# A two-layer graph network on one core: straight code instead of loops, node work in four parts, and a message's first rest made from PSUM

## What was changed

All loops of TensorE, ScalarE and VectorE in `layer0`, and those of TensorE, ScalarE, VectorE and GpSimd in `layer1`, are written out; GpSimd's loop over the gathers and SyncE's loops of `layer1` stay. `prepare`, `nodes` and `finish` work in four parts of 12, 12, 12 and 13 node tiles; in `prepare` the sampled ids are counted ahead of the norms, and the ids of the first two blocks are loaded there. In `layer0` the one-hot tiles have two buffers, the 35 matmuls that place a window come in one go in the middle of the next window's ranking (the last window's own ones right after its ranking), and the first rest of a message is made from PSUM; the PSUM buffer is free again after this instruction and no longer after the relu. In `nodes` ScalarE, no longer VectorE, keeps the float copy of q, k and v.

```diff
+PARTS = [(0, 12), (12, 24), (24, 36), (36, NT)]
-PAIR = 12 * PER
+PAIR = 2 * PER
...
 def prepare
...
+            for c, (a, e) in enumerate(PARTS):
+                whole = min(e, NT - 1)
+                sp.dma_start(t["x"][:, a:whole, :], x[a * P:whole * P, :].rearrange("(t p) f -> p t f", p=P)).then_inc(s_x[c], 16)
+                if c == 0:
+                    sp.dma_start(si[:, :], sampled).then_inc(s_s, 16)
...
+            for m in range(2):
+                sp.dma_start(t["block_ids"][m][:, :], src[P * WT * m:P * WT * (m + 1)].rearrange("(p k) -> p k", k=WT)).then_inc(t["ids_in"][m], 16)
...
-            layer_norm(v, link, t["x"], t["h"], sq, st, s_h, s_sqrt, 1)
-            v.tensor_scalar(t["h"][:, 0:NT, :], t["h"][:, 0:NT, :], 0.0, None, ALU.max).then_inc(s_h, 1)
...
+            for c, (a, e) in enumerate(PARTS):
+                v.wait_ge(s_x[c], 32 if e == NT else 16)
+                layer_norm(v, link, t["x"], t["h"], sq, st, s_h, s_sqrt, c + 1, a, e)
+                v.tensor_scalar(t["h"][:, a:e, :], t["h"][:, a:e, :], 0.0, None, ALU.max).then_inc(s_h, 1)
...
 def layer0, TensorE
...
                 for c in range(NC):
                     a, m = at_chunk[c], RC[c]
+                    if c == 2 and not first:
+                        placing(n - 1, 1 - s)
...
-                    pe.wait_ge(s_rl, n * NGR + (g - 1))
+                    pe.wait_ge(s_r1, n * NGR + (g - 1))
...
             def window(n, s, half):
                 bring(n, s)
+                if isinstance(n, int) and n == NT - 1:
+                    placing(n, s)
                 for g in range(NGR):
                     sums(n, s, half, g)
                     if g:
-                        placing(n, g - 1)
                         add(n, g - 1)
-                placing(n, NGR - 1)
                 add(n, NGR - 1)
...
-            for n in range(3):
+            for n in range(NT):
                 window(n, n % 2, n // 2)
-            with pe.Fori(0, (NT - 3) // 2) as o:
-                window(o * 2 + 3, 1, o + 1)
-                window(o * 2 + 4, 0, o + 2)
...
 def layer0, VectorE
...
-                v.tensor_tensor(to[:, 0:m, 1, 0:F], to[:, 0:m, 0, 0:F], top[:, 0:m, 0, 0:F], ALU.subtract).then_inc(s_r1, 1)
+                v.scalar_tensor_tensor(to[:, 0:m, 1, 0:F], pre[(s + g) % 2][:, 0:m * F].rearrange("p (t f) -> p t f", f=F), 0.0, top[:, 0:m, 0, 0:F],
+                                       ALU.max, ALU.subtract).then_inc(s_r1, 1)
...
 def nodes, VectorE
...
+            average(0)
+            norms(0, lambda k: None)
+            for c in range(1, len(PARTS)):
+                first = pairs[c - 1][0]
+
+                def pair_before(k):
+                    rest_of(first + k)
+                    if k:
+                        low_of(first + k - 1)
+
+                average(c)
+                norms(c, pair_before)
+                low_of(first + 5)
...
 def layer1, TensorE (ScalarE, GpSimd and VectorE alike)
...
-            with pe.Fori(0, TURNS) as o:
+            for o in range(TURNS):
...
 def finish
...
+            for c, (a, e) in enumerate(PARTS):
+                whole = min(e, NT - 1)
+                sp.wait_ge(s_done, c + 1)
+                sp.dma_start(out[a * P:whole * P, :].rearrange("(t p) f -> p t f", p=P), t["x"][:, a:whole, :]).then_inc(s_o, 16)
```

More of the change, by code:

```diff
@@ L41 @@
 MW = F + 2
-assert sum(RC) == WT and NT % 2 == 1 and sum(BLOCKS) == ET
+assert sum(RC) == WT and NT % 2 == 1 and [e for a, e in PARTS[:-1]] == [3 * QT, 6 * QT, 9 * QT] and BLOCKS[1] == WT and sum(BLOCKS) == ET
 def last_block(n):
@@ L117, in gnn @@
         t["sum"] = t["out"][:, :, 0:MW]
-        prepare(nc, t, x, sampled, w1, b1, w2, b2, gamma, beta, wq, wk, wv, atable)
+        t["block_ids"] = [sb(f"block_ids{n}", [P, WT], I32) for n in range(2)]
+        t["ids_in"] = [keep.enter_context(nc.semaphore(f"block_ids_in{n}")) for n in range(2)]
+        prepare(nc, t, x, src, sampled, w1, b1, w2, b2, gamma, beta, wq, wk, wv, atable)
         layer0(nc, t, src, dst, edge, atable, a_rows, id_rows)
@@ L302, in layer0 @@
         eT = [sb(f"edges_turned{n}", [P, WIN]) for n in range(2)]
-        block_ids = [sb(f"block_ids{n}", [P, WT], I32) for n in range(2)]
+        block_ids, s_bi = t["block_ids"], t["ids_in"]
         GB = [sb(f"gathered{n}", [P, WT * F]) for n in range(2)]
@@ L314, in layer0 @@
         bins = sb("bin_of", [P, WT], BF16)
-        OH = sb("bin_onehots", [P, WT, NT], BF16)
-        OHv = sb("bin_places", [P, WT, 2, NT], BF16)
+        OH = [sb(f"bin_onehots{n}", [P, WT, NT], BF16) for n in range(2)]
+        OHv = [sb(f"bin_places{n}", [P, WT, 2, NT], BF16) for n in range(2)]
         low = sb("lowest", [P, WT])
@@ L320, in layer0 @@
         rank = sb("rank", [P, WT])
-        RK = sb("rank_onehots", [P, WT, P], BF16)
+        RK = [sb(f"rank_onehots{n}", [P, WT, P], BF16) for n in range(2)]
         cnt = sb("earlier_tiles", [WT, NT], BF16)
@@ L449, in window @@
                 counts(n)
+                if not (isinstance(n, int) and n == 0):
+                    placed(n - 1)
+                if isinstance(n, int) and n == NT - 1:
+                    placed(n)
                 for g in range(NGR):
                     relu(n, s, g)
-                placed(n)
-            for n in range(3):
+            for n in range(NT):
                 window(n, n % 2)
-            with act.Fori(0, (NT - 3) // 2) as o:
-                window(o * 2 + 3, 1)
-                window(o * 2 + 4, 0)
             act.wait_ge(s_pl_out, 32 * NT)
@@ L468, in bring @@
                 for k in range(WT):
-                    last = pe.matmul(pcnt[:, :], later[:, WT - 1 - k:2 * WT - 1 - k], OH[:, k, :], start=(k == 0), stop=(k == WT - 1))
+                    last = pe.matmul(pcnt[:, :], later[:, WT - 1 - k:2 * WT - 1 - k], OH[s][:, k, :], start=(k == 0), stop=(k == WT - 1))
                 last.then_inc(s_cnt, 1)
@@ L482, in bring, with placing @@
                     last.then_inc(s_rk, 1)
[L484 to L493, removed]
+            def placing(n, s):
+                pe.wait_ge(s_rdy, n + 1)
+                if not (isinstance(n, int) and n == 0):
+                    pe.wait_ge(s_row, n)
+                for k in range(WT):
+                    last = pe.matmul(ppl[:, :], OHv[s][:, k, :, :].rearrange("p c n -> p (c n)"), RK[s][:, k, :], start=(k == 0), stop=(k == WT - 1))
+                last.then_inc(s_pl, 1)
             def sums(n, s, half, g):
@@ L559, in decode, with onehots @@
                 linked(v.tensor_tensor(bins[:, :], hi[:, 0, :], out_of[:, :], ALU.add), n, 2)
-            def onehots(n):
-                if not (isinstance(n, int) and n == 0):
-                    v.wait_ge(s_pl, n)
+            def onehots(n, s):
+                if not (isinstance(n, int) and n < 2):
+                    v.wait_ge(s_pl, n - 1)
                 for a, m in PIECES:
-                    last = v.tensor_tensor(OH[:, a:a + m, :], wide(bins[:, a:a + m], m, NT), tall(t["rowb"][:, 0:NT], m, NT), ALU.is_equal)
+                    last = v.tensor_tensor(OH[s][:, a:a + m, :], wide(bins[:, a:a + m], m, NT), tall(t["rowb"][:, 0:NT], m, NT), ALU.is_equal)
                 last.then_inc(s_oh, 1)
@@ L627, in _ @@
             last.then_inc(s_c, 1)
-            for n in range(3):
+            for n in range(NT):
                 window(n, n % 2, n // 2)
-            with v.Fori(0, (NT - 3) // 2) as o:
-                window(o * 2 + 3, 1, o + 1)
-                window(o * 2 + 4, 0, o + 2)
 def steps_beyond(eng, t, layer):
@@ L773, in nodes @@
         mT = sb("sums_turned", [F + 1, 2, QT * P])
-        hT = sb("h_turned2", [F, 2, QT * P])
+        hT = sb("h_turned2", [F, 2, 2 * P])
         rest = sb("rest2", [P, 2, 2, 3 * F])
-        ptr = [pb(f"turned2_{i}", [P, QT * P]) for i in range(2)]
+        ptr = [pb(f"turned2_{i}", [F + 1, QT * P]) for i in range(2)]
+        pht = [pb(f"h_turned_up{i}", [F, 2 * P]) for i in range(2)]
         pm = [pb(f"times_w2_{i}", [P, QT * F]) for i in range(2)]
@@ new lines, in turn, with times @@
+            def turn(g):
+                if g >= 2:
+                    pe.wait_ge(s_mT, g - 1)
+                for k in range(wide(g)):
+                    last = pe.transpose(ptr[g % 2][:, k * P:k * P + P], t["sum"][:, QT * g + k + 1, 0:F + 1], t["idf"][:, :])
+                last.then_inc(s_tr, 1)
+            def times(g):
+                pe.wait_ge(s_mT, g + 1)
+                if g >= 2:
+                    pe.wait_ge(s_y, g - 1)
+                for k in range(wide(g)):
+                    last = pe.matmul(pm[g % 2][:, k * F:k * F + F], mT[:, g % 2, k * P:k * P + P], t["w2"][:, :], start=True, stop=True)
+                last.then_inc(s_pm, 1)
@@ new lines, in turn_h, with project @@
+            def turn_h(g):
+                if g >= 2:
+                    pe.wait_ge(s_hT, g - 1)
+                for k in range(pair(g)):
```

(122 more changed lines are left out.)

240 lines of the change are left out of this document (106 added, 134 removed).

## The program it belongs to

```python
h = jnp.maximum(_layernorm(x, axis=-1), 0.0)
# layer 0
z = jnp.concatenate([h[src], edge_feat], axis=-1)
m = jax.nn.relu(z @ W1 + b1) @ W2 + b2
msum = jax.ops.segment_sum(m, dst, num_segments=n_nodes)
h_new = msum / jnp.maximum(deg, 1.0)[:, None]
x = x + gamma * layernorm(h_new + h) + beta
h = jnp.maximum(_layernorm(x, axis=-1), 0.0)
# layer 1, rows = src, cols = dst
q, k, v = (h[rows] @ qTrans), (h[cols] @ kTrans), (h[cols] @ vTrans)   # 4 heads of 16
expAtt = jnp.exp(jnp.clip(jnp.einsum('ehd,ehd->eh', q, k), -10.0, 10.0))
att = expAtt / (segment_sum(expAtt, rows)[rows] + 1e-08)
x = x + segment_sum(att[:, :, None] * v, rows)
```

## The kernel as it stood

| | before |
|---|---|
| median of 3 runs | 3619.58 us (3619.12 to 3622.77) |
| profiled execution, its own time | 3623.79 us |
| span of the profile | 3622.0 us, 80596 instructions |
| TensorE matmul busy | 2361.1 us, 65% |
| VectorE busy | 2691.1 us, 74% |
| ScalarE busy | 818.5 us, 23% |
| GpSimd busy | 2326.7 us, 64% |
| instructions' own DMA queues | 2.77 MB and 0.75 MB |

### One profiled run, no edit

The page is one execution under the profiler, slowest core; times in us unless marked ns, Lnnn a source line. Parts: engine busy times, 40 slices in busy tenths (PEclk is TensorE's granted clock), DMA queues, the critical chain, the costliest instruction groups (busy, mean ns, idle before and its releaser), DMA issues. The chain is left out here.

```text
span 3622.0 us, 80596 instructions
## 1 busy us (share of the span) xinstructions
PE 2361.1 (65%) x28686; PEld 1969.6 (54%) x28686; DVE 2691.1 (74%) x7882; ACT 818.5 (23%) x2133; POOL 2326.7 (64%) x2318
## 2 busy tenths in 40 slices
PE   4246665555556666555566666568888888888885
PEld 3134444434344444434444545368878887888884
DVE  5347776666667777666777774788988988889996
ACT  1001111101011111110111111234444444444442
POOL 1777777777777777777777750046656665666664
PEclk9867666666667676666666775589999999999998
DMA  3356555555556555555655550034434444444432
GB/s 71 91 142 153 131 129 128 129 128 129 129 136 151 137 129 129 129 128 128 154 141 129 131 133 1 0 116 142 141 130 143 141 142 131 141 141 143 142 135 86
DMA packets 174896, 451.90 MB, mean 125 GB/s; under 512 B 78204, under 2 KB 86172, under 8 KB 156460
## 3 DMA queue, kind: packets, MB, share of 16 engines
q1 hardware_dynamic: 116552, 393.72, 37.5%
q0 software_dynamic: 51712, 53.25, 7.4%
q10 hardware_dynamic: 6372, 1.41, 0.2%
HBM read 383.50 MB, written 64.73 MB: 124 GB/s over the span
## 5 line engine op out<-in xcount | busy, mean ns | idle before, releaser
L406 POOL DMA_INDIRECT gathered<-a_table,block_ids x1612 | 1586.0, 984 | 560.0 <-issue 491.3
L1064 POOL TENSOR_TENSOR messages<-messages 128x476 f32<-128x476 f32 x343 | 336.7, 982 | 564.8 <-DVE messages L1109 564.8
L597 DVE TENSOR_TENSOR messages<-messages 128x256 f32<-128x256 f32 (+1 forms) x441 | 184.3, 418 | 499.6 <-ACT messages L446 487.1
L445 ACT ACTIVATE messages<-before_relu 128x256 f32<-128x256 f32 (+1 forms) x441 | 167.6, 380 | 1529.0 <-PE before_relu L505 1526.9
L505 PE MATMUL before_relu<-rows_of_a,identity_f 128*128 128x256 f32 (+1 forms) x882 | 322.9, 454 | 258.8 <-DMA rows_of_a<-a_rows_by_edge 258.8
L988 PE MATMUL kv_up<-qkv_parts,gathers 128*128 128x128 bf16 x7203 | 461.5, 220 | 0.0
L1067 POOL TENSOR_TENSOR messages<-messages 128x476 f32<-128x476 f32 x343 | 398.9, 1163 | 62.1 <-POOL messages L1064 62.1
L988 PEld LDWEIGHTS kv_up<-qkv_parts,gathers 128*128 128x128 bf16 x7203 | 410.7, 98 | 0.0
L1025 ACT COPY scatter<-scatter_turned 128x896 bf16<-128x896 bf16 x343 | 310.9, 907 | 365.0 <-PE scatter_turned L975 365.0
L1084 DVE TENSOR_SCALAR gathers<-id_rows_spread,iota_part_from 128x1792 bf16<-128x1792 bf16 x343 | 384.8, 1122 | 4.6 <-DMA id_rows_spread<-id_rows 4.6
L997 PE MATMUL sums<-messages,scatter 128*128 128x204 bf16 x2401 | 278.1, 254 | 166.3 <-POOL messages L1067 166.3
(11 more groups left out here) (176 smaller groups left out, 3610.2 us busy)
## 6 DMA issues: line engine op xcount, KB each, us to landing
id_rows_spread<-id_rows SPq DMA_DIRECT2D x343, 448.0 KB, 3.6
edges_turned<-edge SPq DMA_DIRECT2D x196, 560.0 KB
rows_of_a<-a_rows_by_edge SPq DMA_DIRECT2D x49, 1120.0 KB
a_rows_by_edge<-gathered SPq DMA_DIRECT2D x44, 1120.0 KB, 4.3
gathered<-a_table,block_ids POOLq DMA_INDIRECT x1612
qkv_table<-qkv_parts SPq DMA_DIRECT2D x50, 144.0 KB, 3.5
a_rows_by_edge<-gathered SPq DMA_DIRECT2D x4, 576.0 KB, 2.8
a_table<-a_rows SPq DMA_DIRECT2D x13, 128.0 KB, 2.0
```

The lines of the kernel that those rows point to most:

```text
L406: pool.indirect_dma_start(GB[s][:, k * F:k * F + F], None, atable, bass.IndirectOffsetOnAxis(block_ids[s][:, k:k + 1], 0)).then_inc(s_gb[s ...
L1064: pool.tensor_tensor(m[:, :, 1, :], m[:, :, 0, :], top[:, :, 0, :], ALU.subtract).then_inc(s_r1, 1)
```

## Forecast, written ahead of the run

The prediction took GpSimd's row of 1612 gathers as layer 0's bound, untouched by the change. Savings of 16 + 10 + 45 + 12 + 5 = 88 us gave 3531 us, range 3500 to 3560 us.

## Measured

The edit saved 1.7% of the run time.

| | before | after |
|---|---|---|
| median of 3 runs | 3619.58 us | 3557.04 us (3556.58 to 3559.93) |
| ratio after to before | | 0.983, 95% interval 0.9811 to 0.985 |
| span of the profile | 3622.0 us | 3554.8 us |

The change takes 62.5 us off, 1.7%: faster, as forecast, inside the range of 3500 to 3560 us but near its upper end and not at 3531 us.

A forecast was written before the change was run, and what follows sets the result against it.

The forecast's parts named there:

- The five terms of the forecast, 88 us: Savings summed: gathers' start 16 us, layer 0 tail 10, node stage 45, layer 1 12, `finish` 5.
- The gathers set the pace of layer 0, so the code around them gains nothing: Layer 0: GpSimd's row of 1612 gathers is the bound; faster windows and straight code pay only where gathers are not awaited.
- The gathers start about 16 us earlier: Before layer 0: by parts TensorE first turns node tiles at about 18 us, not 33.03 us; about 16 us saved.
- The gathers take 1.288 us apiece whatever the change does: Layer 0: 1612 gathers start 1.288 us apiece, from 70.95 to 2147.24 us; nothing in the change takes one away.
- The last windows end 10 us sooner after the gathers: Layer 0 tail: placing moved out of the two last windows brings the last sum some 10 us sooner.
- The node stage saves 45 us: Node stage, 150 us: VectorE's waits for TensorE and ScalarE shrink as two phases interleave with the norms; 45 us saved.
- Straight code in layer 1 saves 12 us: Layer 1: straight code removes TensorE's waits at four loop ends, 12.7 us in all; 12 us saved.
- `finish` in parts saves 5 us: Finish: the store starts after one add of 3.43 us; four parts let it start earlier, 5 us saved.
- The strongest way to the other side: Both layers: fetching straight code stalls 98 windows and rows, 3.8 us each at most; about 3900 us; chance of slower 0.04.

## Review

### Why the prediction was right in its sign and range, and 26 us off in its size

The main cause of the 62.5 us that the change gained is that four stretches of the one chain through the kernel each became 12 to 18 us shorter. By the two profiles, whose spans differ by 67.2 us, layer 1 without its loops takes 18.0 us less, the norm in parts lets the first gather start 17.4 us sooner, the row of gathers takes 14.3 us less since VectorE holds up fewer of them, and the node stage in parts takes 12.3 us less.

That the time lies within the range of 3500 to 3560 us is in part luck. The five terms of the forecast, 88 us, gave 51.9 us between the profiles; 14.3 us came from the row of gathers, which was put at nothing. Without these the time would be some 3571 us, an estimate from the median and that row.

- **The gathers set the pace of layer 0, so the code around them gains nothing: right in its outcome for the kernel before, its reason only in part.** With the loops of layer 0 written out alone in the kernel before, the time stayed the same (ratio 1.0, 0.999 to 1.001): the windows became faster, and TensorE's last wait for gathered rows grew from 2.7 to 9.6 us. But the forecast took the gathers as the only limit, and the windows are one as well. From 1766.5 us on, the last eleven windows of the kernel before run at their own pace of 39 to 41 us. With the last gather 15.1 us sooner and the windows as before, the last window's sum came only 9.0 us sooner, as no window waited for gathered rows after 1740 us. Nor does the step hold for every loop: with loops around the changed windows the kernel took 3701.48 us, since VectorE stood for 9.5 and 4.1 us in every turn with nothing to wait for, and the windows fell behind the gathers.
- **The gathers start about 16 us earlier: right.** The norm in four parts lets TensorE turn the first node tiles at 16.89 us instead of 33.03 us, and the first gather starts 17.4 us sooner; nothing up to the last gather gives that back. The first gather of the kernel before waited last for the load of its block ids, that of the changed kernel did not; the parts and the early ids were not tried apart.
- **The gathers take 1.288 us apiece whatever the change does: wrong.** The step left out that VectorE can make a gather longer: the first rest of a message (the message minus its upper half) read two SBUF tiles before, and reads one and PSUM now. A gather's mean fell from 984 to 975 ns, and the row of 1612 took 14.3 us less. With this rest made from PSUM as the only change to the kernel before, the mean was 975 ns and the last gather started 15.1 us sooner; of the gathers that start within a first rest, none of 137 took over 1.03 us, where 46 of 118 had. With this rest alone put back to SBUF in the changed kernel these were 23 of 98, and the row took 2070.2 us, against 2057.1 to 2065.0 us in three runs with it from PSUM. So 5 to 17 us of the row belong to where the first rest reads. Less of it shows in the time: the rest from PSUM alone gains 6.5 us (ratio 0.9985, 0.9976 to 0.9995), as the old windows then run at their own pace at the end, and taken out of the changed kernel it costs 2.9 us, which is not clear of noise.
- **The last windows end 10 us sooner after the gathers: wrong in size, it was 1.2 us.** The forecast took the placing out of the last two windows. But it runs in the next window's ranking, and the last window has no next: its own 35 matmuls stand ahead of its sums. By the trace the last window takes 42.9 us from the sum before it to its own, and took 39.1 us before; what the window ahead of it gained (38.4 us instead of 40.8 us) was given back. No run tried another place for them, or the moved placing alone.
- **The node stage saves 45 us: right in its mechanism, mis-sized; it saved 12.3 us.** The forecast had no row for the 45 us; it is as much as all of VectorE's idle time in the stage. VectorE is busy for 104.8 us of 149.8 us before and for 102.2 us of 137.5 us after: 45.0 us of idle time became 35.4 us. In parts, TensorE's fixed order puts W2 products and turns of later parts ahead of the q, k, v that VectorE waits for, twice for 5.8 us. With nothing but that order changed, the wait for q, k, v fell from 16.2 to 6.0 us, the stage took 127.4 us, and the gain over the kernel before rose from 62.5 to 77.0 us, of which 10.1 us are the stage's, a part of them perhaps the clock's. The other 25 us of idle time were not tried.
- **Straight code in layer 1 saves 12 us: right in its mechanism, too small; it saved 18.0 us.** The sum counted TensorE's own waits, 12.7 us in all, and put them at four loop ends. They are four waits at two ends of turns, up to 3.8 us each and some 6.4 us to an end. VectorE stood there too, for up to 4.0 us, and the row of splits on GpSimd, which waits for VectorE, lost 8 us at each of the two, 15.9 us in all. With these loops back the stage took 1199.8 us again, against 1182.1 us, and 12.2 us of the gain in time were gone.
- **`finish` in parts saves 5 us: it saved 3.0 us.** What follows VectorE's last add takes 4.4 us instead of 9.9 us (from 3550.39 to 3554.8 us, and from 3612.08 to 3622.0 us before), since the earlier parts' stores have run by then (their last packet ends at 3550.3 us). But VectorE's own work of the stage takes 11.4 us in parts instead of 8.9 us, and the sum had left that out.
- **The strongest way to the other side, straight code that has to be fetched and stalls, did not come.** In the changed kernel no wait of 3 us or more without a releaser stands on TensorE or VectorE in the two layers' steady stretches; such stalls showed in the kernels with loops. The forecast's price for one, 3.8 us, was that of a single wait; an end of a turn cost 8 us in layer 1 and 13.6 us on VectorE around the changed windows.

### What to carry to other kernels

When a stage with idle time is cut into parts, count only the waits that the new order of each engine can really fill: follow the engine that feeds the busy one, instruction by instruction, past every buffer with two slots. When a row of GpSimd gathers sets the pace, look at what VectorE does beside the long ones: a change that takes none of them away can still shorten them. Then look how far off the next limit is: where the work behind the row is hardly faster than the row, a shorter row alone pays only in part. The cost of a loop's end has to be read from the pace of the stage across it, and for the very loop in question.

### What the runs showed of the hardware that was not expected

A VectorE instruction that reads two SBUF tiles holds up a gather that GpSimd issues beside it. Two gathers in the timeline of the kernel before with the two rests of one message (L597, L599), the second of them issued while a rest runs:

```profile
1030.69 0.95 POOL L406 DMA_INDIRECT gathered<-a_table,block_ids  x1 [0.30 <-issue]
...
1031.38 0.42 DVE L597 TENSOR_TENSOR messages<-messages 128x256 f32<-128x256 f32 x1 [0.82 <-ACT messages L446]
...
1031.84 0.43 DVE L599 TENSOR_TENSOR messages<-messages 128x256 f32<-128x256 f32 x1
...
1031.94 1.14 POOL L406 DMA_INDIRECT gathered<-a_table,block_ids  x1 [0.30 <-issue]
```

The gather that starts within the 0.43 us of the second rest takes 1.14 us. The one before it, already 0.69 us under way when the first rest starts, takes 0.95 us. From 300 to 2000 us of the kernel before, a gather that starts while VectorE stands idle never takes over 1.03 us (0 of 363), nor one that starts while VectorE reduces the ranks from PSUM (0 of 71); one that starts while VectorE makes `bin_places` from two SBUF tiles always does (92 of 92), and within the two rests 78 of 246 do. While VectorE compares one SBUF tile with a column (L571, L590) it is 13 of 410. With the first rest from PSUM in the same kernel, none of the 137 that start within it do. The Trainium skill, page "SBUF — State Buffer", section "SBUF: two separate sides", says that VectorE and GpSimd share one pair of ports as an exclusive lock, and that VectorE takes it also with two SBUF inputs, against a GpSimd instruction that reads SBUF. The trace agrees in kind: the gather reads its block ids from SBUF, and with the first rest from PSUM in the kernel before, the second rest, which still reads two SBUF tiles, still has 42 long ones among the 105 gathers that start within it.

A loop's end is not one price: 0.16 us on VectorE in layer 0 of the kernel before, 9.5 and then 4.1 us on VectorE in a loop around the changed windows, and in layer 1 of the kernel before, at each of two ends of 84-unit turns, some 6.4 us of TensorE's own waits and 8 us in the row of splits on GpSimd.
